# The third term of the shifted scores takes its operands on the partitions of k instead of those of q

## The chip, the cores and the metric

The kernel runs on the 8 cores of one Trainium2 chip, one image of the batch of 8 on each core, without any exchange between cores. The metric is device time in microseconds (us) of the slowest core. The engines are named as in the profile: PE (TensorE, the matmuls; PEld are its weight loads), DVE (VectorE), ACT (ScalarE), POOL (GpSimd) and SP (SyncE, whose queue issues DMAs here). Each engine runs its own instruction stream in program order and waits on semaphores for the others.

## The reference

```python
x = x + _L0_conv_ref(_gn(x), Wq, bq, Wk, bk, Wv, bv)   # attention along the width, q, k, v from 3x3 convolutions
x = x + _L1_conv_ref(_gn(x), w, b)                      # a scan over the width, 128 steps

def _L0_conv_ref(X, ...):
    q = _conv_same(X, Wq, bq); k = _conv_same(X, Wk, bk); v = _conv_same(X, Wv, bv)   # dilation 2
    scores = einsum('bhqf,bhkf->bhqk', q, k)
    return einsum('bhqk,bhkf->bhqf', softmax(scores, axis=-1), v)

def step(h, xcol):                # L1, from the last column to the first
    g = relu(conv_col(xcol + h) + b)      # 5 taps along the height
    return (g, g)
```

`x` is (8, 64, 128, 32) in float32: 64 image rows of 128 columns and 32 channels. Scores are formed for each image row: 128 x 128 with a contraction over 32 channels. `_gn` normalises each channel over height and width.

## The kernel before, in words

The attention works on groups of 8 image rows (`NG` = 8 groups, g = 0 to 7). For each group PE runs the convolution for q and k together (`conv_qk`, L1010, into 128 partitions by 512 columns), ACT takes it out of PSUM twice (`kk` in float16, `qk` in float32, L512 and L513), DVE copies `kk` to `qq` (L830), and POOL forms the low part `qkl = qk - qq` (L376). The 128 partitions are two halves j of 64, each with 32 partitions of q and then 32 of k. A product needs both of its factors on the same partitions, so SP moves rows from one set of 32 partitions to the other by DMA, two moves (j = 0, 1) of 32 KB at each step: the high rows of k onto the partitions of q in `kk` (L285, needs `qq_done`), the low rows of q onto the partitions of k in `qq` (L288, needs `qkl_done`), and the low rows of k onto the partitions of q in `kl` (L292). For the groups in `BY_POOL` = (0, 1, 7) the last pair is issued by POOL instead (L380), right behind the subtraction.

PE uses them twice. `scores` (L1036) forms the scores of high rows alone, from which DVE takes the row maximum (L847). `shifted_scores` forms the scores again in full and subtracts the maximum: 8 matmuls over 64 partitions, high k times high q plus high k times low q (L1065, waits for `ql_moved`); 8 matmuls over 32 partitions, low k times high q (L1071, waits in `k_lows_moved`); 8 that subtract the maximum (L1076). ACT then takes the exponential twice (`pt` in float32, `ph` in float16; L555 and L556, for the last three groups by halves in L559 and L560). The low part `pl = pt - ph` is formed by DVE (L853), and for the last groups by POOL (L411). `values` (L967) multiplies with v, DVE divides (L811), PE transposes back (L1107), DVE adds the residual (L803) and gathers statistics for the second normalisation.

The order on PE is written out in `step` (L1126): scores of g, convolution of g + 2, transposes of g - 2, shifted scores of g, the convolution for v of g + 1, values of g - 1. For group 0, `conv_qk(2)` runs ahead of `shifted_scores(0)`. After group 5 the rest is written out line by line: shifted scores of 6, scores of 7, transposes of 4, values of 5, shifted scores of 7, and so on. `values` of group 5 waits for one half of `pl` from DVE (`pl_done`) and for the other from POOL (`pl_pool`); POOL forms it at once behind its DMAs for group 7.

On SP all moves stand in one queue, in the order of the groups: `move(0)`, `move(1)`, and then `move(g + 2)` in step g. SP waits at each step, so whatever stands behind waits too. Then follow the stores of the scan. The scan (L1172 to L1265) is a chain of 128 steps between PE and DVE that begins when the second normalisation is known.

Of the kernel before, what the change touches and what calls it, by code (L numbers as in the profile page):

```python
# [34 lines left out]
P = 128  # L35
# [30 lines left out]
FILL_FROM = 6  # L66


BY_POOL = (0, 1, NG - 1)

def build(nc, x_rows, x_taps, w_conv, w_scan, bias_row, out):
    with ExitStack() as ctx:
        def sb(name, shape, dt=F32):
            return ctx.enter_context(nc.sbuf_tensor(name, shape, dt))
# [4 lines left out]
        def sem(name):  # L79
            return ctx.enter_context(nc.semaphore(name))  # L80
# [22 lines left out]
        kk = [sb(f"kk{s}", [P, TP * W], F16) for s in range(4)]  # L103
        qq = [sb(f"qq{s}", [P, TP * W], F16) for s in range(4)]
        qkl = [sb(f"qkl{s}", [P, TP * W], F16) for s in range(4)]
        kl = [sb(f"kl{s}", [P, TP * W], F16) for s in range(4)]
        vh = [sb(f"vh{s}", [P, 2 * TP, C + 1], F16) for s in range(2)]
        vl = [sb(f"vl{s}", [P, 2 * TP, C + 1], F16) for s in range(2)]

# [120 lines left out]

        xn_done = sem("xn_done"); xn1_ok = sem("xn1_ok"); hi0_rest = sem("hi0_rest"); hi_done = sem("hi_done"); lo_done = sem("lo_done")
        qk_mm = sem("qk_mm"); v_mm = sem("v_mm"); kk_done = sem("kk_done"); qk_done = sem("qk_done"); factors = sem("factors"); qk_factors = sem("qk_factors"); qkl_done = sem("qkl_done"); qk_scales = sem("qk_scales")
        qq_done = sem("qq_done"); k_moved = [sem(f"k_moved{s}") for s in range(4)]; ql_moved = [sem(f"ql_moved{s}") for s in range(4)]; kl_moved = [sem(f"kl_moved{s}") for s in range(4)]; kl_by_pool = [sem(f"kl_by_pool{i}") for i in range(len(BY_POOL))]
        v_done = sem("v_done"); s_mm = sem("s_mm"); max_done = sem("max_done"); shifted = sem("shifted")
        exp_done = sem("exp_done"); exp_half = sem("exp_half"); pl_done = sem("pl_done"); pl_pool = sem("pl_pool"); norm_first = sem("norm_first"); t_first = sem("t_first"); resid_first = sem("resid_first"); vh_done = sem("vh_done"); pv_mm = sem("pv_mm"); recip = sem("recip"); norm_done = sem("norm_done")
        t_mm = sem("t_mm"); resid = sem("resid"); bn2 = sem("bn2")
# [29 lines left out]
        @block.sync  # L266
        def _(sp):
            def load(g):
                sp.dma_start(raw[:, g].rearrange("p t w -> p (t w)"), x_taps[g]).then_inc(raw_in[g], 16)

            for q, cols in enumerate(pieces):
                piece = x_rows[P * cols.start:P * cols.stop].rearrange("(p w) -> p w", p=P)
                sp.dma_start(xo[:, cols], piece).then_inc(x_in[q], 16)
            sp.dma_start(wtb[:], w_conv).then_inc(w_in, 16)
            for g in range(NG):
                load(g)

            def move(g, s):  # L280
                q = [slice(2 * C * j, 2 * C * j + C) for j in range(2)]
                k = [slice(2 * C * j + C, 2 * C * (j + 1)) for j in range(2)]
                sp.wait_ge(qq_done, g + 1)
                for j in range(2):
                    sp.dma_start(kk[s][q[j]], kk[s][k[j]]).then_inc(k_moved[s], 16)  # L285
                sp.wait_ge(qkl_done, g + 1)
                for j in range(2):
                    sp.dma_start(qq[s][k[j]], qkl[s][q[j]]).then_inc(ql_moved[s], 16)  # L288
                if g in BY_POOL:
                    return  # L290
                for j in range(2):
                    sp.dma_start(kl[s][q[j]], qkl[s][k[j]]).then_inc(kl_moved[s], 16)  # L292


            sp.dma_start(wb[:].rearrange("p d f -> p (d f)"), w_scan).then_inc(wl_in, 16)
            sp.wait_ge(zeroed, 1)
            for row in (64, 96):
                sp.dma_start(b_row[row:row + 1, :], bias_row).then_inc(wl_in, 16)
            move(0, 0)
            move(1, 1)  # L300

            def step(g, s, quarter):
                if exists(g + 2):
                    move(g + 2, (s + 2) % 4)

            over_groups(sp, step)

            for chunk in range(NCH):
                if chunk < NCH - 1:

                    sp.wait_ge(out_done, chunk + 1)
                else:

                    sp.wait_ge(last_out, SETS)
                sp.dma_start(out[chunk], og[:, chunk % 2]).then_inc(stored[chunk % 2], 16)
            for s in range(2):

                sp.wait_ge(stored[s], 16 * (NCH // 2))

        @block.gpsimd  # L320
        def _(pool):
# [50 lines left out]
            def lo_qk(g, s):  # L372

                pool.wait_ge(qq_done, g + 1)
                pool.wait_ge(qk_done, g + 1)
                nc.gpsimd.tensor_tensor(qkl[s][:], qk[s % 2][:], qq[s][:], ALU.subtract).then_inc(qkl_done, 1)  # L376
                if g in BY_POOL:
                    pool.wait_ge(qkl_done, g + 1)
                    for j in range(2):
                        pool.dma_start(kl[s][2 * C * j:2 * C * j + C],  # L380
                                       qkl[s][2 * C * j + C:2 * C * (j + 1)]).then_inc(kl_by_pool[BY_POOL.index(g)], 16)

            for g in range(2):
                lo_qk(g, g)
# [579 lines left out]
        def _(pe):  # L964
# [74 lines left out]

            def k_lows_moved(g, s, quarter):
                if g in BY_POOL:
                    pe.wait_ge(kl_by_pool[BY_POOL.index(g)], 32)
                else:
                    pe.wait_ge(kl_moved[s], 32 * (quarter + (0 if s in BY_POOL else 1)))


            def shifted_scores(g, s, quarter):

                pe.wait_ge(ql_moved[s], quarter * 32 + 32)
                if g == NG - 2:
                    pe.wait_ge(exp_half, 1)
                    pe.wait_ge(qk_done, NG)
                elif g == NG - 1:
                    pe.wait_ge(exp_done, NG - 2)
                    pe.wait_ge(exp_half, 2)
                elif g >= 1:
                    pe.wait_ge(exp_done, g)
                else:  # L1060
                    pe.wait_ge(qk_done, 2)
                for tp in range(TP):
                    for j in range(2):
                        both, cols = slice(2 * C * j, 2 * C * (j + 1)), slice(W * tp, W * tp + W)
                        nc.tensor.matmul(shifted_bank(g, j)[:, tp, :], kk[s][both, cols], qq[s][both, cols],  # L1065
                                         start=(tp == 0), stop=False, skip_group_check=True)
                k_lows_moved(g, s, quarter)
                for tp in range(TP):
                    for j in range(2):
                        rows, cols = slice(2 * C * j, 2 * C * j + C), slice(W * tp, W * tp + W)  # L1070
                        nc.tensor.matmul(shifted_bank(g, j)[:, tp, :], kl[s][rows, cols], qq[s][rows, cols],  # L1071
                                         start=False, stop=False, skip_group_check=True)
                pe.wait_ge(max_done, g + 1)
                for j in range(2):
                    for tp in range(TP):
                        last = nc.tensor.matmul(shifted_bank(g, j)[:, tp, :], nmax[s % 2][:, j, tp:tp + 1].to_broadcast([P, P]), identb[:],  # L1076
                                                start=False, stop=(tp == TP - 1), skip_group_check=True)
                last.then_inc(shifted, 1)
# [242 lines left out]
```

## Time and profile before

| | |
|---|---|
| three runs | 136.75 us median (135.51 to 136.83) |
| the profiled execution: its own time | 136.12 us |
| its span, slowest core (core 6) | 134.2 us (all cores 132.9 to 134.2) |
| busy share of the span | PE 87%, DVE 74%, ACT 66%, POOL 33% |
| attention | up to about 62 us |
| scan | from about 67 us to the end |
| DMA queues | q1 (SP) 5332 packets, q0 (POOL) 192, q8 (instructions) 14 |

A kernel's own time is a little longer than the span of its slowest core, from the first to the last instruction (136.12 against 134.2 us). Times in the rows below are microseconds from the start of the span of core 6. A row of the timeline merges neighbours of one kind and gives their count (x2); what stands in square brackets is idle time of the engine just before, and what ended it. The chain of waits follows the work that ended last back from its end, and so shows which work set the time at each moment.

### The profile page before, as it was taken

To read this page: it belongs to the slowest core of one execution; us is meant where nothing else is said; L and a number is where in the kernel's file an instruction comes from. 1 tells how busy PE (TensorE), PEld (TensorE's weight loads), DVE (VectorE), ACT (ScalarE), POOL (GpSimd) and SP (SyncE) were. 2 spreads that over 40 slices of the span, in tenths; PEclk is the share of its full clock that TensorE was granted. 3 is DMA by queue.
4 is the path that set the end of the run, shared out by engine and by line. 5 is a ranking of instruction groups with operands and counts; after the bars stand their busy time and mean duration, and the time that the engine had idled before them with its cause. 6 is when DMAs were issued, how large, how long until landed. Compare 5 with 4: busy or idle time off the path is not lost.

```text
span 134.2 us, 4577 instructions; the slowest of 8 cores (132.9 to 134.2 us)
## 1 busy us (share of the span) xinstructions
PE 116.9 (87%) x1847; PEld 82.3 (61%) x1847; DVE 99.0 (74%) x406; ACT 89.1 (66%) x169; POOL 44.9 (33%) x81
## 2 busy tenths in 40 slices
PE   3968997999999999873289889899999999999981
PEld 1323453785876858662176567786877868677660
DVE  6868796469998898988755567777777777777762
ACT  4007897899996958792399979796958769332000
POOL 6911977308702308770141131313122121300200
PEclk9999999999999999997555555555555555555555
DMA  4999502211111112000000001000101010010101
GB/s 135 144 268 306 215 24 68 59 34 42 34 51 34 39 44 57 17 0 5 0 0 7 0 0 45 20 25 2 38 5 43 5 43 0 5 40 5 40 0 40
DMA packets 5544, 6.51 MB, mean 49 GB/s; under 512 B 1138, under 2 KB 3892, under 8 KB 5524
## 3 DMA queue, kind: packets, MB, share of 16 engines
q1 hardware_dynamic: 5332, 6.04, 16.2%
q8 instruction: 14, 0.23, 0.7%
q0 software_dynamic: 192, 0.20, 0.5%
q14 instruction: 6, 0.05, 0.1%
HBM read 3.57 MB, written 1.08 MB: 35 GB/s over the span
## 4 chain that ended last, share of the span: by engine, by line
PE 65%; DVE 13%; ACT 8%; DMA 7%; issue 3%; SPq 1%; POOL 1%; DVEq 0%; ACTq 0%; POOLq 0%
PE ps_qk L1010 8%; PE ps_t L1220 7%; PE ps_s L1220 7%; PE ps_v L967 6%; PE ps_o L1220 4%; DMA xo<-x_rows 4%; PE ps_v L1220 4%; PE ps_qk L1220 4%; PE ps_x L1220 4%; PE ps_o L967 3%; PE ps_t L1076 3%; DMA qq<-qkl 2%; PE ps_s L1173 2%; PE ps_t L1173 2%; PE ps_t L1065 2%
## 5 line engine op out<-in xcount | busy, mean ns | idle before, releaser
L376 POOL TENSOR_TENSOR qkl<-qk,qq 128x512 f16<-128x512 f32 x8 | 9.4, 1170 | 18.5 <-ACT qk L513 10.5
L607 ACT ACTIVATE res<-xo,wtb 64x128 f32<-64x128 f32 x16 | 8.2, 510 | 5.6 <-POOL og L444 5.5
L847 DVE TENSOR_REDUCE nmax<-ps_s 128x8 bf16<-128x1024 f32 x8 | 9.7, 1215 | 2.6 <-PE ps_s L1036 2.6
L979 PE MATMUL ps_s<-xl 128*128 128x512 f16 x28 | 9.2, 492 | 2.1 <-DVE xl L700 2.1
L577 ACT ACTIVATE xlh<-xo,affine 64x128 f16<-64x128 f32 x15 | 9.1, 604 | 1.4 <-DVE affine L696 1.1
L444 POOL TENSOR_TENSOR og<-og,res 128x264 f32<-128x264 f32 x7 | 5.2, 740 | 13.0 <-ACT og L618 12.9
L526 ACT ACTIVATE gst<-gst,eps 128x1 f32<-128x1 f32 x2 | 0.6, 296 | 12.6 <-DVE gst L672 12.6
L434 POOL TENSOR_TENSOR xrl<-xr,xrh 128x128 f16<-128x128 f32 x7 | 2.9, 420 | 17.8 <-ACT xr L577 17.8
L577 ACT ACTIVATE xl<-xo,affine 64x128 f32<-64x128 f32 x14 | 8.4, 602 | 0.2
L967 PE MATMUL ps_v<-wh,xh 128*128 128x64 f16 x96 | 8.1, 193 | 0.0
L967 PE MATMUL ps_v<-wh,xl 128*128 128x64 f16 x96 | 8.1, 193 | 0.0
L967 PE MATMUL ps_v<-wlo,xh 128*128 128x64 f16 x96 | 8.0, 193 | 0.0
L437 POOL TENSOR_TENSOR xll<-xl,xlh 128x136 f16<-128x136 f32 x7 | 3.1, 441 | 14.4 <-ACT xl L577 14.4
L853 DVE TENSOR_TENSOR pl<-pt,ph 128x1024 f16<-128x1024 f32 (+1 forms) x6 | 7.8, 1302 | 0.0
L512 ACT ACTIVATE kk<-ps_qk,bqk,scales 128x512 f16<-128x512 f32 x7 | 5.5, 781 | 3.3 <-PE ps_qk L1010 2.6
L979 PEld LDWEIGHTS ps_s<-xl 128*128 128x128 f16 x28 | 3.3, 125 | 6.7 <-issue 3.6
L411 POOL TENSOR_TENSOR pl<-pt,ph 128x512 f16<-128x512 f32 x5 | 5.8, 1161 | 1.7 <-ACT ph L560 1.7
L967 PE MATMUL ps_o<-vh,ph 128*128 128x33 f16 x64 | 5.8, 179 | 0.5 <-DVE pl L853 0.5
L795 DVE TENSOR_TENSOR xl<-xn,xh 128x512 f16<-128x512 f32 x8 | 6.0, 752 | 0.3 <-ACT xn L488 0.3
L555 ACT ACTIVATE pt<-ps_t,s_scale 128x1024 f32<-128x1024 f32 x5 | 5.6, 1122 | 0.7 <-PE ps_t L1076 0.7
L1010 PE MATMUL ps_qk<-xl,wh 128*128 128x512 f16 x21 | 5.7, 379 | 0.3 <-DVE xl L795 0.3
L967 PE MATMUL ps_o<-vl,ph 128*128 128x33 f16 x64 | 5.8, 178 | 0.0
(298 smaller groups left out, 446.5 us busy)
## 6 DMA issues: line engine op xcount, KB each, us to landing
raw<-x_taps SPq DMA_DIRECT2D x8, 256.0 KB, 8.3
out<-og SPq DMA_DIRECT2D x8, 132.0 KB, 1.8
xo<-x_rows SPq DMA_DIRECT2D x3, 256.0 KB, 3.0
kk<-kk SPq DMA_DIRECT2D x16, 32.0 KB, 1.9
qq<-qkl SPq DMA_DIRECT2D x16, 32.0 KB, 1.9
kl<-qkl SPq DMA_DIRECT2D x10, 32.0 KB, 1.9
wtb<-w_conv SPq DMA_DIRECT2D x1, 289.0 KB, 6.8
xo<-x_rows SPq DMA_DIRECT2D x2, 128.0 KB, 6.3
```

Of the source, the lines that this page charges most:

```text
L376: nc.gpsimd.tensor_tensor(qkl[s][:], qk[s % 2][:], qq[s][:], ALU.subtract).then_inc(qkl_done, 1)
L411: nc.gpsimd.tensor_tensor(pl[s][:, j], pt[s][:, j], ph[s][:, j], ALU.subtract).then_inc(pl_pool, 1)
L555: nc.scalar.activation(pt[s2][:], ps_t[:], ACT.Exp, scale=s_scale[:])
L577: return nc.scalar.activation(to, columns(frm, chunk, odd), ACT.Identity, bias=bi2[frm, 0:1], scale=sc2[frm, 0:1])
L607: nc.scalar.activation(late[to, :, t0:t0 + COLS], columns(frm, chunk, 1), ACT.Identity, bias=bv[frm])
L795: nc.vector.tensor_tensor(xl[s][:, :, DIL:DIL + W], xn[:, s % 2], xh[s][:, :, DIL:DIL + W], ALU.subtract).then_inc(lo_done, 1)
L847: nc.vector.tensor_reduce(nmax[s][:], ps_s[:], AX_X, ALU.max, negate=True).then_inc(max_done, 1)
L853: nc.vector.tensor_tensor(pl[s][:, halves], pt[s][:, halves], ph[s][:, halves], ALU.subtract).then_inc(pl_done, 1)
L967: last = nc.tensor.matmul(out_ap, lhsT, rhs, start=(n == 0), stop=(n == len(pairs) - 1))
L979: nc.tensor.matmul(ps_s[:, 0].rearrange("p t w -> p (t w)"), xl[3][:, 0, 0:P], xl[3][:, :, 0:W], start=True, stop=True)
L1010: last = nc.tensor.matmul(conv_bank(g), w_[:, d, for_qk], x_[s][:, :, DIL * d:DIL * d + W], start=(w_ is wh and x_ is xh and d == 0), stop ...
L1220: mm = nc.tensor.matmul(acc(n), w_[:, d, :], state[:, d:d + width], start=False, stop=last and d == 1, skip_group_check=True)
```

## The change

The third term, low k times high q, is formed on the partitions of k. There the low rows of k already lie in `qkl`, so they are read in place, and what is moved is the high rows of q, from `qq` to a new buffer `qh`. This move needs only `qq_done`, not the subtraction. SP issues it for all groups: for g = 1 to 7 between the moves of k and the moves of the low rows of q, for g = 0 behind the latter. POOL issues no DMA any more, and `BY_POOL`, `kl` and `k_lows_moved` are gone. The count of moves is the same, 6 for each group.

```diff
@@ move, on SP
                 sp.wait_ge(qq_done, g + 1)
                 for j in range(2):
                     sp.dma_start(kk[s][q[j]], kk[s][k[j]]).then_inc(k_moved[s], 16)
+                if g:
+                    for j in range(2):
+                        sp.dma_start(qh[s][k[j]], qq[s][q[j]]).then_inc(qh_moved[s], 16)
                 sp.wait_ge(qkl_done, g + 1)
                 for j in range(2):
                     sp.dma_start(qq[s][k[j]], qkl[s][q[j]]).then_inc(ql_moved[s], 16)
-                if g in BY_POOL:
-                    return
-                for j in range(2):
-                    sp.dma_start(kl[s][q[j]], qkl[s][k[j]]).then_inc(kl_moved[s], 16)
+                if not g:
+                    for j in range(2):
+                        sp.dma_start(qh[s][k[j]], qq[s][q[j]]).then_inc(qh_moved[s], 16)
@@ lo_qk, on POOL
                 nc.gpsimd.tensor_tensor(qkl[s][:], qk[s % 2][:], qq[s][:], ALU.subtract).then_inc(qkl_done, 1)
-                if g in BY_POOL:
-                    pool.wait_ge(qkl_done, g + 1)
-                    for j in range(2):
-                        pool.dma_start(kl[s][2 * C * j:2 * C * j + C],
-                                       qkl[s][2 * C * j + C:2 * C * (j + 1)]).then_inc(kl_by_pool[BY_POOL.index(g)], 16)
@@ shifted_scores, on PE
-                k_lows_moved(g, s, quarter)
+                pe.wait_ge(qh_moved[s], quarter * 32 + 32)
                 for tp in range(TP):
                     for j in range(2):
-                        rows, cols = slice(2 * C * j, 2 * C * j + C), slice(W * tp, W * tp + W)
-                        nc.tensor.matmul(shifted_bank(g, j)[:, tp, :], kl[s][rows, cols], qq[s][rows, cols],
+                        rows, cols = slice(2 * C * j + C, 2 * C * (j + 1)), slice(W * tp, W * tp + W)
+                        nc.tensor.matmul(shifted_bank(g, j)[:, tp, :], qkl[s][rows, cols], qh[s][rows, cols],
                                          start=False, stop=False, skip_group_check=True)
```

On SP, the queue for groups 0 and 1 stood like this before (`kk<-kk` moves high rows of k, `qq<-qkl` low rows of q):

```order
L285 DMA kk<-kk 32x512 [waits qq_done]
L285 DMA kk<-kk 32x512
L288 DMA qq<-qkl 32x512 [waits qkl_done]
L288 DMA qq<-qkl 32x512
L285 DMA kk<-kk 32x512 [waits qq_done]
L285 DMA kk<-kk 32x512
L288 DMA qq<-qkl 32x512 [waits qkl_done]
L288 DMA qq<-qkl 32x512
```

and stands like this now (`qh<-qq` moves high rows of q):

```order
L284 DMA kk<-kk 32x512 [waits qq_done]
L284 DMA kk<-kk 32x512
L290 DMA qq<-qkl 32x512 [waits qkl_done]
L290 DMA qq<-qkl 32x512
L293 DMA qh<-qq 32x512 x2
L284 DMA kk<-kk 32x512 [waits qq_done]
L284 DMA kk<-kk 32x512
L287 DMA qh<-qq 32x512 x2
L290 DMA qq<-qkl 32x512 [waits qkl_done]
L290 DMA qq<-qkl 32x512
```

For group 0 the pair for the third term, which POOL issued beside SP, now follows as a fifth and sixth issue on SP; for group 1 a pair stands between the two pairs that were there.

On POOL, the end of the attention (subtractions for groups 5 to 7, then the low parts of the exponentials of groups 5 to 7) stood like this before:

```order
L376 TENSOR_TENSOR qkl<-qk,qq 128x512 [waits qk_done,qq_done] x3
L380 DMA kl<-qkl 32x512 [waits qkl_done]
L380 DMA kl<-qkl 32x512
L411 TENSOR_TENSOR pl<-pt,ph 128x512 [waits pv_mm,exp_half] x2
L411 TENSOR_TENSOR pl<-pt,ph 128x512 [waits pv_mm,exp_done]
L411 TENSOR_TENSOR pl<-pt,ph 128x512 [waits pv_mm,exp_half]
L411 TENSOR_TENSOR pl<-pt,ph 128x512 [waits pv_mm,exp_done]
```

and stands like this now:

```order
L377 TENSOR_TENSOR qkl<-qk,qq 128x512 [waits qk_done,qq_done] x3
L407 TENSOR_TENSOR pl<-pt,ph 128x512 [waits pv_mm,exp_half] x2
L407 TENSOR_TENSOR pl<-pt,ph 128x512 [waits pv_mm,exp_done]
L407 TENSOR_TENSOR pl<-pt,ph 128x512 [waits pv_mm,exp_half]
L407 TENSOR_TENSOR pl<-pt,ph 128x512 [waits pv_mm,exp_done]
```

Two DMA issues are gone from between the last subtraction and the first low part.

## Rows read from the trace of the kernel before

**Rows 1.** The chain of waits: start us, us, what.

```profile
...
19.61 2.98 DMA qq<-qkl
...
22.64 0.40 PE ps_t L1065 x8
23.03 0.33 PE ps_t L1071 x8
...
27.34 0.33 PE ps_t L1065 x8
...
53.15 1.67 DVE pl L853
...
54.87 0.77 PE ps_o L967 x24
...
```

**Rows 2.** One stretch: length, busy PE, PEld, DVE, ACT, POOL, PEclk, DMA, GB/s.

```profile
22.60:52.40 29.80, 29.77 (x583) 21.55 (x585) 24.48 (x42) 26.39 (x39) 11.23 (x13) 1.00 0.16 45
```

**Rows 3.** PE in order of time, start of group 0 and before values of 5.

```profile
22.64 0.40 PE L1065 MATMUL ps_t<-qq,kk 64*128 64x128 f16 x8 [0.92 <-DMA qq<-qkl]
...
53.91 0.44 PE L1107 MATMUL ps_x<-ident,on 128*128 128x128 f32 x2
```

**Rows 4.** SP's issues in order of time: start us, us, line, count.

```profile
19.06 0.51 SPq L288 DMA_DIRECT2D qq<-qkl  x1
...
19.61 1.71 SPq L288 DMA_DIRECT2D qq<-qkl  x1
...
21.36 1.22 SPq L285 DMA_DIRECT2D kk<-kk  x2
...
22.63 1.22 SPq L288 DMA_DIRECT2D qq<-qkl  x2
...
25.16 1.22 SPq L288 DMA_DIRECT2D qq<-qkl  x2
...
48.32 1.65 SPq L292 DMA_DIRECT2D kl<-qkl  x1
...
50.10 1.14 SPq L285 DMA_DIRECT2D kk<-kk  x2
51.74 1.14 SPq L288 DMA_DIRECT2D qq<-qkl  x2
```

**Rows 5.** The view of tile qq, the moves' time from issue to landing.

```profile
DMA to landing us min/median/max: 1.8/1.9/3.6
```

**Rows 6.** DMA issues on the page: KB each, median us to landing.

```profile
kl<-qkl POOLq DMA_DIRECT2D x6, 32.0 KB, 1.8
```

**Rows 7.** DMA queues on the page: packets, MB, share of 16 engines' span.

```profile
q8 instruction: 14, 0.23, 0.7%
```

**Rows 8.** Short stretches, columns as in the stretch view above.

```profile
19.65:19.85 0.20, 0.20 (x2) 0.00 (x0) 0.20 (x3) 0.20 (x2) 0.20 (x1) 1.00 0.40 82
...
55.30:55.45 0.15, 0.15 (x13) 0.15 (x10) 0.15 (x1) 0.15 (x1) 0.15 (x1) 1.00 0.39 109
```

**Rows 9.** POOL in order of time.

```profile
19.34 1.22 POOL L380 DMA_DIRECT2D kl<-qkl  x2 [0.31 <-POOL qkl L376]
...
22.03 1.01 POOL L380 DMA_DIRECT2D kl<-qkl  x2 [0.29 <-POOL qkl L376]
...
52.02 1.05 POOL L380 DMA_DIRECT2D kl<-qkl  x2 [0.30 <-POOL qkl L376]
53.08 1.17 POOL L411 TENSOR_TENSOR pl<-pt,ph 128x512 f16<-128x512 f32 x1
```

**Rows 10.** DVE's subtraction pl by form: count, busy us, mean ns.

```profile
L853 DVE TENSOR_TENSOR pl<-pt,ph 128x1024 f16<-128x1024 f32 x5 | 6.1, 1215 | 0.0
...
L853 DVE TENSOR_TENSOR pl<-pt,ph 128x512 f16<-128x512 f32 x1 | 1.7, 1739 | 0.0
```

**Rows 11.** ACT in order of time: the first halves of ph, groups 5 and 6.

```profile
51.05 0.68 ACT L560 ACTIVATE ph<-ps_t,s_scale 128x512 f16<-128x512 f32 x1
...
54.34 0.68 ACT L560 ACTIVATE ph<-ps_qk,s_scale 128x512 f16<-128x512 f32 x1
```

More of the change, by code:

```diff
@@ L66 @@
 FILL_FROM = 6
-BY_POOL = (0, 1, NG - 1)
 def build(nc, x_rows, x_taps, w_conv, w_scan, bias_row, out):
@@ L105, in build @@
         qkl = [sb(f"qkl{s}", [P, TP * W], F16) for s in range(4)]
-        kl = [sb(f"kl{s}", [P, TP * W], F16) for s in range(4)]
+        qh = [sb(f"qh{s}", [P, TP * W], F16) for s in range(4)]
         vh = [sb(f"vh{s}", [P, 2 * TP, C + 1], F16) for s in range(2)]
@@ L232, in build @@
         qk_mm = sem("qk_mm"); v_mm = sem("v_mm"); kk_done = sem("kk_done"); qk_done = sem("qk_done"); factors = sem("factors"); qk_factors = sem("qk_factors"); qkl_done = sem("qkl_done"); qk_scales = sem("qk_scales")
-        qq_done = sem("qq_done"); k_moved = [sem(f"k_moved{s}") for s in range(4)]; ql_moved = [sem(f"ql_moved{s}") for s in range(4)]; kl_moved = [sem(f"kl_moved{s}") for s in range(4)]; kl_by_pool = [sem(f"kl_by_pool{i}") for i in range(len(BY_POOL))]
+        qq_done = sem("qq_done"); k_moved = [sem(f"k_moved{s}") for s in range(4)]; ql_moved = [sem(f"ql_moved{s}") for s in range(4)]; qh_moved = [sem(f"qh_moved{s}") for s in range(4)]
         v_done = sem("v_done"); s_mm = sem("s_mm"); max_done = sem("max_done"); shifted = sem("shifted")
@@ L1038, in scores @@
                 last.then_inc(s_mm, 1)
[L1042 to L1046, printed above, removed]
             def shifted_scores(g, s, quarter):
```

## The prediction

> **What bounds the kernel now.** I read the chain of waits first, since the change touches DMAs and a DMA costs only where somebody waits for it last. In it one move stands behind PE's start on the shifted scores of group 0: the low rows of q, from 19.61 to 22.59 us [rows 1]. From 22.64 us on, the chain is PE alone for 30 us, and the stretch view says the same: PE is busy 29.77 of the 29.80 us up to 52.40 us [rows 2]. So no move of groups 1 to 6 costs anything today, and an earlier one gains nothing. At the end of the attention the chain leaves PE for DVE: the subtraction `pl` of group 5 runs from 53.15 for 1.67 us, and PE's values of group 5 start behind it at 54.87 us [rows 1]. What follows, to the start of the scan, hangs on that point, and the scan itself is untouched. There are thus two places to price: the start of group 0 and the end of the attention.
>
> **Group 0.** Removed from POOL are two issues (1.22 us) [rows 9] that nobody waited for: PE started L1071 at 23.03 us, directly behind the 0.33 to 0.40 us of L1065 [rows 1, 3]. Added to SP are two issues behind the low rows of q, at the slot where the moves of k for group 1 stood before: from 21.36, 1.22 us for the pair [rows 4]. The second thus starts at 21.36 + 0.63 = 21.99 us. With 1.9 us to landing [rows 5] it lands at 23.9 us. PE wants it at 23.03 us. That is a new wait of 0.87 us, with some 0.05 us to wake up **+0.92 us**, and by rows 2 nothing behind it absorbs it: all of it arrives at 52.40 us. The bounds: below nothing is added if the pair lands by 23.03 us, above 1.7 us more is added if it takes the 3.6 us of the slowest move [rows 5]. I take the median, since the slot is one that ran smoothly.
>
> The slot is so late because the second move of low q took SP 1.71 us to issue, where a pair otherwise takes 1.14 to 1.22 us [rows 4]. Does that stall stay? It could be POOL's DMAs beside it, which go away: they run from 19.34 us [rows 9]. Against that, POOL's DMAs at 22.03 and 52.02 us stand beside SP's pairs of 1.22 and 1.14 us, and SP stalls for 1.65 us at 48.32 us with no DMA of POOL near [rows 4, 9]. What stands beside the stall is something else: at 19.65 to 19.85 us DMA engines are busy for 0.40 x 16 x 0.20 = 1.28 us with 82 GB/s x 0.20 us = 16.4 KB [rows 8], and 0.23 MB over 14 packets of the instruction queue is 16.4 KB each [rows 7]. So one instruction packet holds one DMA engine for 1.28 us, and SP's issue waits behind it. I assume that such a packet comes at a point of an engine's program, and PE's program, much the longest, is as long as before up to this point. So I take it that the stall stays.
>
> The Trainium skill, page "Runtime: NRT & Kernel Launch", section "Instruction fetch mechanics", says that a sequencer fetches its program in blocks of 16 KiB by its own DMA queue and that the crossing is mostly hidden. The trace agrees on the size; by "hidden" the stall would be POOL's and would go, and the sum would be the one of the second rival below.
>
> The Trainium skill, page "DMA: Bandwidth & Descriptors", section "Specifications", gives about 1 us to the first byte for a DMA issued by GpSimd and about 0.6 us from the sync queue; by that the new move would land 0.4 us sooner and the group 0 term be an estimated 0.5 us. Here POOL's moves land in 1.8 us and SP's in 1.9 us [rows 5, 6], so the measurement decides and I give nothing for the change of queue.
>
> **Groups 1 to 6.** Each pair costs SP about 1.2 us, and low q now stands one pair later in its group. The tightest is group 1. Its low q moves to the slot at 25.16 us; the second starts at 25.79 and lands at 27.7 us. PE wants it at 27.34 us today [rows 1] and 0.92 us later, 28.26 us, with the new wait. Cover is 0.5 us, and if it fails, PE waits by as much. In later groups SP waits for work. The wait on `qh` is over before the one on low q, since `qh` is issued first. The matmuls keep count and size. Zero.
>
> **End of the attention.** All times here are those of before; the 0.92 us moves them all alike. POOL was free at 52.02 - 0.30 = 51.72 us, and issued DMAs for 1.05 us before its own half of `pl` at 53.08 us, 1.17 us long [rows 9]. DVE's half of `pl` lies beside it and takes 1.74 us; a whole `pl`, of twice the size, takes 1.215 us alone, so a half alone is 0.61 us [rows 10]. DVE thus waits until POOL ends at 54.25 us and then works. Without the issues POOL's half starts when its input is there, at 51.05 + 0.68 = 51.73 us [rows 11], and ends at about 53.0 us, before DVE reaches its own at 53.15 us. DVE then ends at 53.76 us instead of 54.82 us. That is 1.06 us earlier, but what is late next takes half of it. PE ends its transposes at 53.91 + 0.44 = 54.35 us [rows 3], so the values of group 5 start at about 54.3, 0.55 us earlier, and end at 55.1 us. The shifted scores of group 7 need the first half of `ph` of group 6, done at 54.34 + 0.68 = 55.02 us [rows 11], and low q of group 7. The latter now stands behind the new pair: moves of k from 50.10 for 1.14, the pair to about 52.5, the second low q at 53.15, landed at 55.05 us [rows 4, 5]. Three things come together at 55.0 to 55.1 us, against 55.63 us before (54.87 + 0.77). **-0.55 us.** The bounds: -1.06 us if PE could follow DVE at once, 0 if one of the three is 0.5 us later.
>
> **Sum.** 136.12 + 0.92 - 0.55 = 136.5 us for the profiled execution. Its time lies 0.63 us under the median of the three runs (136.75 us), so on the median's footing it is 137.1 us. I forecast the middle, **136.8 us**: no change that can be told, since a measurement of this kernel tells about 1% (1.37 us; the three runs alone span 1.0%).
>
> **Rivals.**
> - *Low q of group 7 comes too late (slower).* Its last move lands at 55.05 us, and an instruction packet comes while PE runs the values of group 5: at 55.30 us, 0.39 x 16 x 0.15 = 0.94 us long [rows 8]. With these values 0.55 us earlier the packet comes at about 54.75 us, 0.3 us ahead of the landing. If it catches a part of the move, that part lands like the slowest one, 3.6 us after issue instead of 1.9 us [rows 5]: PE starts 1.7 us later than forecast. It decides once the packet starts before the data have passed, which needs a shift of some 0.2 us. Time: 136.5 + 1.7 = 138.2 us. For it: the two times are that close, and the metric is the slowest of 8 cores. Against it: most of a move's data pass well before it is told landed. Chance 0.17.
> - *The stall on SP goes with POOL's DMAs (faster).* Low q of group 0 is issued at 19.61 for 0.6 us and lands at 21.5 us, so that PE starts without its idle 0.92 us, at 21.72 us [rows 3]. Then `qh` binds: its second move starts at 20.9 and lands at 22.8 us, against 23.03 us before, -0.2 us. With the end, -0.75 us: 135.4 us. Against it are the stalls that have no DMA of POOL beside them. Chance 0.13.
> - *The end gains nothing*, because DVE's long half has another cause than POOL, or another wait takes its place: 136.12 + 0.92 = 137.0 us. For it: three waits come within 0.1 us. Chance 0.12.
> - *The forecast*: 0.58.
>
> **Range and chances.** From 135.4 us (the second rival) to 138.2 us (the first at its price); outside lie the second rival's lower half, the upper part of the first on the median's footing, and runs that spread. Faster by over 1% needs more than any case gives but a part of the second rival with both bounds in its favour: 0.06. Slower by over 1%: nearly all of the first rival and a little of the third, 0.18. Within 1%: 0.76.
>
> **What the profile will show.** Right: PE idle of about 0.9 us before the third term of group 0, ended by the DMA of `qh`; SP's second low q of group 0 still at about 1.7 us; DVE's half of `pl` for group 5 at about 0.6 us, POOL's half ended before it; values of group 5 some 0.4 us later than before on the whole. Wrong: PE idle ahead of the shifted scores of group 7, ended by low q (first rival); no slow issue on SP and no idle in group 0 (second); a `pl` of 1.7 us still (third). Any idle of PE in groups 1 to 6 would show the cover there as too thin.

## The result and the profile after

The change makes the kernel slower: 141.35 us (median of five runs, 139.67 to 142.67), against 136.75 us for the kernel before in the same rounds (median of five, 135.51 to 138.86). The ratio is **1.031, 95% interval 1.026 to 1.037**. The ratios, here and below, leave out executions that lie over 1.5% above the fastest of their kernel or in which one die is over 1% longer than the other at a lower clock: of the change two of five, the profiled one among them, and of the kernel called both early five of twelve. The forecast was 136.8 us with a range up to 138.2 us; the time lies above it, and above the slower rival's price.

The readings below come mainly from core 3 (136.9 us; 133.3 us before), with core 5, the slowest (139.6 us; 133.9 us before), beside it; what is told of them shows on both dies.

PE in order of time on core 3, the rows that answer to [rows 3] (start us, us, what; idle before it and what ended that):

```profile
21.45 0.40 PE L1054 MATMUL ps_t<-qq,kk 64*128 64x128 f16 x8 [0.71 <-DMA qq<-qkl]
22.71 0.40 PE L1060 MATMUL ps_t<-qh,qkl 32*128 32x128 f16 x8 [0.86 <-DMA qh<-qq]
...
56.30 0.23 PE L1054 MATMUL ps_t<-qq,kk 64*128 64x128 f16 x1 [1.62 <-DMA qq<-qkl]
```

The first wait was there before. The second, 0.86 us ahead of the third term (now L1060), and the third, 1.62 us ahead of the shifted scores of group 7, are new. The chain of waits of core 3 shows both moves, which answers to [rows 1]:

```profile
18.62 1.50 SPq L290
20.16 0.58 SPq L293
20.78 1.88 DMA qh<-qq
22.71 0.40 PE ps_t L1060 x8
23.10 0.55 PE ps_t L1065 x8
23.65 1.05 PE ps_v L963 x36
24.70 0.33 PE ps_s L1032 x8
25.03 2.05 PE ps_qk L1006 x9
...
52.86 3.39 DMA qq<-qkl
57.25 0.54 PE ps_t L1065 x4
57.79 0.43 PE ps_qk L1065 x4
58.22 1.90 PE ps_v L963 x36
```

SP's second low q of group 0 (L290) still takes 1.50 us to issue, `qh` stands behind it and lands in 1.88 us, as forecast. At the end the last low q of group 7 takes 3.39 us to land instead of 1.9. And a third thing is to be read here: the convolution for v (L963, 36 matmuls) takes 1.05 us at 23.65 and 1.90 us at 58.22. The windows (columns as in [rows 2]) say why:

```profile
54.00:54.02 0.02, 0.02 (x5) 0.02 (x4) 0.02 (x1) 0.02 (x1) 0.00 (x0) 1.00 3.48 819
...
54.04:54.45 0.41, 0.41 (x22) 0.41 (x20) 0.41 (x1) 0.41 (x2) 0.00 (x0) 1.00 0.25 75
55.10:55.40 0.30, 0.00 (x0) 0.00 (x0) 0.30 (x2) 0.30 (x2) 0.30 (x1) 1.00 0.06 7
...
24.40:27.40 3.00, 3.00 (x38) 1.48 (x36) 2.32 (x3) 2.97 (x6) 0.00 (x0) 1.00 0.19 55
57.00:59.90 2.90, 2.90 (x50) 2.72 (x45) 0.00 (x0) 1.59 (x3) 0.39 (x2) 0.50 0.00 0
```

In the first row 819 GB/s x 0.02 us are 16.4 KB, and 3.48 x 16 x 0.02 = 1.11 us: an instruction packet that starts at 54.0 us and holds one DMA engine until 55.1 us. A view counts a packet where it starts, hence the share over 1. Beside it, at 54.04 to 54.45 us, pass about 30 KB (75 GB/s x 0.41 us) of the 32 KB of the last move of low q of group 7, issued at 52.86 us. Behind it, at 55.10 to 55.40 us, follow about 2 KB more (7 GB/s x 0.30 us), the rest of that move, and the move is told landed at 56.25 us. The last row shows the granted clock: 0.50 (the 1.2 GHz level) from 57.0 to 59.9 us, where it was 1.00 before the change. On core 5 the same happens at the start as well. Two windows and the chain of core 5:

```profile
24.40:27.40 3.00, 3.00 (x43) 2.17 (x40) 0.71 (x1) 3.00 (x4) 0.00 (x0) 0.50 0.19 55
58.60:62.80 4.20, 3.81 (x60) 3.42 (x61) 0.30 (x1) 1.60 (x3) 0.96 (x2) 0.50 0.00 0
```

```profile
24.30 1.81 PE ps_v L963 x36
26.11 0.54 PE ps_s L1032 x8
26.64 2.60 PE ps_qk L1006 x9
...
55.02 3.92 DMA qq<-qkl
```

Against 1.05, 0.33 and 2.05 us for the same three pieces on core 3 these are 0.76 + 0.21 + 0.55 = 1.52 us. Five of the eight cores (0, 2, 4, 5, 6) show the lower clock at 23 to 28 us, cores 1, 3 and 7 don't, though their waits are as long (0.86 to 0.89 us); and seven of the eight (all but core 2) show it again from 56.6 to 58.8 us on, where it came at 60 us or later before.

The pieces of `pl` are as forecast. Tile `pl` on core 3 (duration min/median/max) and POOL in order of time, to be held against [rows 10] and [rows 9]:

```profile
L849 DVE TENSOR_TENSOR pl<-pt,ph x6: 681/1216/1217, 26.2 to 52.8; 128x1024 f16<-128x1024 f32 x5, 128x512 f16<-128x512 f32 x1
...
51.54 1.16 POOL L407 TENSOR_TENSOR pl<-pt,ph 128x512 f16<-128x512 f32 x1
```

From the start of the group-0 shifted scores on, core 3 and core 5 add up like this (start times of the same lines before and after):

| stretch | core 3: before, after | core 5: before, after |
|---|---|---|
| shifted scores of 0 to their third term | 0.33, 1.26: +0.93 | 0.33, 1.25: +0.92 |
| to values of 5 | 31.90, 31.22: -0.68 | 31.90, 32.74: +0.84 (-0.68 + 1.52 of lower clock) |
| to shifted scores of 7 | 0.70, 2.37: +1.67 | 0.71, 2.90: +2.19 |
| to the second normalisation | 10.80, 12.16: +1.36 | 10.81, 12.76: +1.95 |
| scan | 68.1, 68.5: +0.4 | 67.4, 67.8: +0.4 |

The scan varies by as much between cores of one run (67.4 to 68.1 us before); I make nothing of its 0.4 us. The third row is the wait for low q of group 7. The fourth is the lower clock behind it: on core 3 the convolution for v takes 0.85 us more and the terms that subtract the maximum (L1065, 0.54 + 0.43 us, 0.55 us for the eight at full clock) 0.42 us more, 1.27 of the 1.36 us. Core 2, the one core without the lower clock there, takes 10.8 us from the shifted scores of 7 to the second normalisation (10.7 before). On core 5 the two stretches at the lower clock make about 1.52 + 1.95 = 3.5 us of the 5.7 us by which it is longer than before.

### The profile page after: what moved, and what is told of

Read it like the earlier page. It is cut to its first block, busy times and chain, and to the rows that moved or that the text cites. A ratio compares the mean times of both kernels' runs of the same rounds, so it can differ in the third digit from the quotient of the medians.

```text
span 139.6 us, 4577 instructions; the slowest of 8 cores (136.8 to 139.6 us)
## 1 busy us (share of the span) xinstructions
PE 115.5 (83%) x1847; PEld 81.3 (58%) x1847; DVE 94.0 (67%) x406; ACT 89.7 (64%) x169; POOL 41.1 (29%) x75
## 4 chain that ended last, share of the span: by engine, by line
PE 55%; DVE 16%; DMA 9%; ACT 8%; SPq 5%; issue 5%; POOL 1%; DVEq 0%; ACTq 0%; POOLq 0%
PE ps_qk L1006 6%; PE ps_v L963 6%; PE ps_s L1209 6%; PE ps_t L1209 5%; DMA xo<-x_rows 4%; DVE gr_hi L920 4%; DVE gl_hi L920 4%; PE ps_v L1209 3%; PE ps_o L1209 3%; PE ps_qk L1209 3%; PE ps_x L1209 3%; DMA qq<-qkl 3%; PE ps_t L1065 2%; PE ps_o L963 2%; SPq L290 2%
## 5 line engine op out<-in xcount | busy, mean ns | idle before, releaser
L963 PE MATMUL ps_v<-wh,xl 128*128 128x64 f16 x96 | 8.8, 205 | 0.0
L963 PE MATMUL ps_v<-wh,xh 128*128 128x64 f16 x96 | 8.8, 204 | 0.0
L963 PE MATMUL ps_v<-wlo,xh 128*128 128x64 f16 x96 | 8.8, 204 | 0.0
L849 DVE TENSOR_TENSOR pl<-pt,ph 128x1024 f16<-128x1024 f32 (+1 forms) x6 | 6.9, 1149 | 0.0
L799 DVE SCALAR_TENSOR_TENSOR xo<-ps_x,unscale_v,xo 128x256 f32<-128x256 f32 x7 | 3.4, 479 | 4.6 <-PE ps_x L1096 4.6
L963 PEld LDWEIGHTS ps_v<-wh,xh 128*128 128x128 f16 x96 | 5.7, 106 | 0.6 <-DVE wlo L780 0.5
L963 PE MATMUL ps_o<-vh,ph 128*128 128x33 f16 x64 | 6.0, 183 | 0.0
```

Source lines behind the costliest of these rows:

```text
L849: nc.vector.tensor_tensor(pl[s][:, halves], pt[s][:, halves], ph[s][:, halves], ALU.subtract).then_inc(pl_done, 1)
L963: last = nc.tensor.matmul(out_ap, lhsT, rhs, start=(n == 0), stop=(n == len(pairs) - 1))
```

## The experiments

Ratios are to the kernel before on the same chip. "Late" means behind the wait at group 7, "early" behind the one at group 0.

| kernel | moves of `qh` | ratio (95%) |
|---|---|---|
| the change | all on SP | 1.031 (1.026 to 1.037) |
| start by POOL | group 0 by POOL | 1.011 (1.006 to 1.017) |
| end by POOL | group 7 by POOL | 1.011 (1.005 to 1.017) |
| three by POOL | groups 0, 1, 7 by POOL | 0.998 (0.995 to 1.002) |
| group 0 first | on SP, ahead of low q for group 0 too | 1.023 (1.016 to 1.029) |
| low q of 7 first | group 0 by POOL, group 7 on SP behind low q | 1.013 (1.010 to 1.017) |
| fill 0 / fill 7 / fill both | as the change, PE kept busy in the waits | 1.030 / 1.028 / 1.021 |
| start by POOL, fill 7 | group 0 by POOL, PE kept busy at 7 | 1.011 (1.007 to 1.014) |
| shift | as the change, PE's program 45 matmuls longer | 1.018 (1.013 to 1.023) |
| both early | 0 by POOL, 7 by POOL ahead of the subtraction | 0.994 (0.991 to 0.998) |
| both early, shift | both | 0.998 (0.995 to 1.002) |

**Undo one end at a time.** `BY_POOL` names the groups whose `qh` POOL issues behind its subtraction and SP leaves out, (0,) for the start, (7,) for the end and (0, 1, 7) for three; PE waits on their semaphores.

```diff
+BY_POOL = (0,)
                 nc.gpsimd.tensor_tensor(qkl[s][:], qk[s % 2][:], qq[s][:], ALU.subtract).then_inc(qkl_done, 1)
+                if g in (0,):
+                    pool.wait_ge(qkl_done, g + 1)
+                if g in (0,):
+                    for j in range(2):
+                        pool.dma_start(qh[s][2 * C * j + C:2 * C * (j + 1)], qq[s][2 * C * j:2 * C * j + C]).then_inc(qh_by_pool[BY_POOL.index(g)], 16)
```

Start by POOL:

> The changed kernel, but the high rows of q of group 0 are moved by POOL behind its subtraction, as the low rows of k were before; groups 1 to 7 stay on SP. Theory A (two waits, each followed by a stretch at the lower clock): PE has the third term of group 0 directly behind the first (0.33 us instead of 1.26 us), no granted clock of 0.5 at 23 to 28 us on any core, and from the first to the last shifted scores about 33.5 us on all cores instead of 35 us on five of them; the end still waits for low q of group 7 for 1.6 us or more. About 138.2 us. Theory B (nearly all of the loss arises at the end of the attention): as slow as the change, about 140.5 us. Theory C (the start alone matters): as the kernel before, about 136 us.

End by POOL:

> The changed kernel, but the high rows of q of group 7 are moved by POOL behind its subtraction, as the low rows of k were before; groups 0 to 6 stay on SP. Theory A: the wait of 0.9 us at the third term of group 0 stays, and on some cores the clock falls there; low q of group 7 lands before PE wants it, DVE's half of pl takes 1.74 us again. About 138.5 us. Theory B (the end holds nearly all): about 137 us, 0.9 us over the kernel before. Theory C (the start alone): as slow as the change, about 140.5 us.

Three by POOL:

> The changed kernel with the moves of groups 0, 1 and 7 issued by POOL behind its subtractions, as before: what is left of the change is the third term on the partitions of k and, for groups 2 to 6, the early moves. Theory A: both waits are gone, 136 us, no difference from the kernel before that can be told. Rival (the third term itself is dearer on the partitions of k, or the early moves disturb groups 2 to 6): over 137.5 us, and longer than 32.6 us from the first to the last shifted scores.

With the start by POOL the third term follows 0.33 us behind the first on all cores and no core has the early lower clock; the wait at 7 stays (33.5 to 34.1 us from the third term of 0 to the shifted scores of 7, instead of 32.6). With the end by POOL it is the reverse: the wait at the third term stays (0.55 to 0.89 us), two cores (0 and 4) still show the early lower clock, and low q of 7 is in time; the end is 0.2 us later than before on the other six (32.8 instead of 32.6 us), as DVE's half of `pl` takes 0.2 us longer. DVE's half of `pl` shows POOL's part in it. The tile `pl` with the end by POOL, then with three by POOL, both core 3:

```profile
L855 DVE TENSOR_TENSOR pl<-pt,ph x6: 1215/1216/1932, 26.0 to 52.6; 128x1024 f16<-128x1024 f32 x5, 128x512 f16<-128x512 f32 x1
```

```profile
L852 DVE TENSOR_TENSOR pl<-pt,ph x6: 1215/1216/1749, 25.2 to 51.8; 128x1024 f16<-128x1024 f32 x5, 128x512 f16<-128x512 f32 x1
```

The half takes 1.93 and 1.75 us as soon as POOL's issues stand ahead of POOL's own half, and 0.68 us without. On every core of these runs where the two halves overlap, DVE's ends 0.55 to 0.56 us behind POOL's, which fits the forecast's reading that it waits until POOL ends. With three by POOL everything is as before (32.6 us on all cores) though the third term runs on the partitions of k. So the new operands and the early moves of groups 2 to 6 cost nothing; the whole loss comes from the two ends. (Group 1 is POOL's here; in the change itself no core has PE idle for over 0.25 us between the third term of group 0 and the shifted scores of 7.) Each end undone takes off 2 points of the 3.1.

**What holds `qh` of group 0.** Two ways to bring it sooner: ahead of low q on SP, or with the instruction packet elsewhere. For the second, 7 of the 19 warm matmuls ahead of the kernel were dropped and 52 narrow ones added, which compute nothing that is used; every later block of PE's program is thereby fetched 45 matmuls earlier. The two edits, in this order:

```diff
-                if g:
+                if g in (0, 1, 2, 3, 4, 5, 6, 7):
                     for j in range(2):
                         sp.dma_start(qh[s][k[j]], qq[s][q[j]]).then_inc(qh_moved[s], 16)
...
-                if not g:
-                    for j in range(2):
-                        sp.dma_start(qh[s][k[j]], qq[s][q[j]]).then_inc(qh_moved[s], 16)
```

```diff
-WARM = (19, 4, 5)
+WARM = (12, 4, 5)
             keep_warm(WARM[0])
+            for _ in range(52):
+                nc.tensor.matmul(ps_s[:, 0, 0, 0:16], xl[3][:, 0, 0:P], xl[3][:, 0, 0:16], start=True, stop=True)
```

> The changed kernel with the high rows of q of group 0 on SP ahead of low q, as for the other groups. Theory A with the instruction packet as the cause of SP's slow issue: SP issues the pair while POOL still subtracts, the slow issue ends at the same time as before (0.37 us behind the packet's end), low q lands as before, PE has no wait at the third term; the end as in the change: about 138.2 us. Rival (the slow issue is a fixed price of that position in the queue): low q comes 1.2 us later, PE waits as long as in the change, at the first term instead of the third: about 140.5 us.

> The changed kernel with the same moves in the same order; of the 19 matmuls at PE's start 7 are left out and 52 of 16 columns put in, so that PE's program is 45 matmuls longer ahead of group 0, and its instruction packets come 45 matmuls sooner. Theory A with the instruction packet as the cause of both waits: the slow issue leaves low q of group 0, which lands at about 21.5 us; the third term waits until about 22.8 us; low q of group 7 lands 1.9 us after its issue; no early stretch at the lower clock; about 135.5 us, though no move stands elsewhere in the queue. Rival (the added place in SP's queue is the cause, the packet a bystander): both waits stay and the time is 140 to 141 us.

Group 0 first: SP and PE in order of time on core 5, then the same of the shifted program on core 4.

```profile
19.01 2.68 SPq L290 DMA_DIRECT2D qq<-qkl  x2
...
23.03 0.40 PE L1051 MATMUL ps_t<-qq,kk 64*128 64x128 f16 x8 [2.11 <-DMA qq<-qkl]
```

```profile
17.93 1.14 SPq L290 DMA_DIRECT2D qq<-qkl  x2
...
20.52 0.40 PE L1054 MATMUL ps_t<-qq,kk 64*128 64x128 f16 x8
21.67 0.40 PE L1060 MATMUL ps_t<-qh,qkl 32*128 32x128 f16 x8 [0.75 <-DMA qh<-qq]
```

With `qh` first, the stalled pair is low q all the same (2.68 us for two issues), a slot later, and PE waits 2.11 us for it (1.20 to 1.72 us on the other cores; the two waits of the change add up to 1.53 to 2.01 us): the wait only moves to the first term, as the rival had it. The ratio, 1.023, lies between the two expectations; three cores instead of five show the early lower clock. With the program shifted, the same pair goes in 1.14 us and PE has no idle time ahead of the first term, POOL's issues being absent in both. So the stall of SP belongs to the place in PE's program, not to POOL. But `qh` as the last pair still costs 0.71 to 0.76 us on all cores: nearly all of the new wait (0.86 to 0.89 us) is the place in the queue, and the stall makes the wait ahead of the first term, which was there before. The shift is no remedy, and its theory missed the time (about 135.5 us expected, ratio 1.018 measured). On four cores the altered start shows a granted clock of 0.50, beginning at 9 to 11 us. At the end the packet now meets pairs a little earlier in the queue: six cores wait 0.6 to 1.1 us for low q of group 7, and core 0 waits 1.5 us for high k.

**What the lower clock costs.** Fillers are matmuls of 512 columns whose values nobody reads, placed where PE waited: 4 and 4 at group 0, 7 ahead of the shifted scores of 7.

```diff
+            def filler(count, after):
+                pe.wait_ge(max_done, after)
+                for _ in range(count):
+                    nc.tensor.matmul(ps_s[:, 0].rearrange("p t w -> p (t w)"), wh[:, 0, for_qk], xh[0][:, :, 0:W], start=True, stop=True)
             def shifted_scores(g, s, quarter):
+                if g == 0:
+                    filler(4, 1)
+                if g == NG - 1:
+                    filler(7, NG)
```

The second filler(4, 1) stands ahead of the wait for `qh`. At group 0 alone, at group 7 alone, at both, and at group 7 with group 0 by POOL:

> The changed kernel with 4 matmuls of 512 columns, whose results nobody uses, ahead of the shifted scores of group 0 and 4 ahead of its third term, so that PE works where it waited. Theory A with idle PE as the cause of the lower clock: low q and high q land as in the change and PE's third term starts no sooner, but no core has a granted clock of 0.5 between 20 and 30 us, and from the third term of group 0 to the shifted scores of group 7 all cores take about 33.5 us instead of 35 us on most: about 139 us, 1.5 us less than the change. Rival (the clock falls for another reason than PE's idle time): the stretch at 0.5 stays, 140.5 us.

> The change with the same moves, and 7 unread matmuls of 512 columns more on PE ahead of the shifted scores of group 7 only. Theory (each longer idle time of PE has a price of its own in lower clock behind it): no clock of 0.5 at 56 to 60 us, the stretch from the shifted scores of 7 to the second normalisation takes 10.4 to 10.8 us instead of 11.6 to 12.8, cores with 0.5 at about 24 us are left, ratio 1.018 to 1.025. Rival (the clock has no price in the time of the slowest core, the waits are all): ratio 1.028 to 1.034.

> The change with the same moves, and unread matmuls of 512 columns in all the places where PE waited: 4 and 4 at group 0, 7 ahead of the shifted scores of group 7. Theory (waits and lower clock are two costs): no clock of 0.5 before 59 us on any core, the third term of group 0 0.97 us later than before, 33.9 us from there to the shifted scores of 7 (1.3 us more than before), 10.4 to 10.8 us behind them, so 2.3 us in all: ratio 1.014 to 1.020; against the change's 1.031 the clock is then worth 1.1 to 1.7 %. Rival (the waits are all): ratio 1.026 to 1.034.

> The change with group 0's high rows of q moved by POOL (as in the run that gave 1.011), and 7 matmuls of 512 columns more on PE, whose values nobody reads, just ahead of the shifted scores of group 7, where PE waited for low q for 1.6 to 2.1 us. Theory (the wait is one cost, and PE's idle time brings a second one, a lower granted clock behind it): the wait ends at the same time, PE is busy through it, no core falls to 0.5 at 55 to 60 us, the convolution for v behind it takes 1.05 us instead of up to 1.9 us, and what is left is the wait alone, 1.0 to 1.6 us over the version whose low q is in time: ratio 1.003 to 1.008. Rival (the lower clock at 55 to 60 us has nothing to do with the idle time): the clock falls all the same and the ratio stays at 1.011 or more.

Windows with both filled, core 3, in the stretches that stand above for the change:

```profile
24.40:27.40 3.00, 3.00 (x41) 1.57 (x37) 2.18 (x2) 2.97 (x5) 0.00 (x0) 1.00 0.18 53
57.00:59.90 2.90, 2.90 (x86) 2.67 (x80) 0.47 (x1) 1.71 (x3) 0.67 (x2) 1.00 0.00 0
```

All eight cores are at 1.00 in both stretches, though low q and `qh` are no earlier: the third term is 0.97 us later than before, the shifted scores of 7 come 33.96 to 34.08 us behind it (32.6 before), the second normalisation 10.4 to 10.8 us behind these. The time falls from 1.031 (1.026 to 1.037) to 1.021 (1.018 to 1.024). So in these executions PE's idle time, and not a transfer, brings the lower clock, and by this run it is worth about 1 point, 1.4 us. The other 2.1 are the waits and what the fillers add to them: the cores of the change without the early lower clock (1, 3 and 7) have the shifted scores of 7 at 33.4 to 33.8 us. My range for this run ended at 1.020: the two waits of core 3 are 0.97 + 1.36 = 2.3 us, and 0.021 x 135.6 = 2.9 us were measured; 0.6 us stay unplaced. Filling one wait alone gained next to nothing (1.030 at group 0, where a gain of 1.5 us was expected; 1.028 at group 7, where 1.018 to 1.025 was expected). In the profiled execution one core in eight with a lower clock at the other end sets the time: with group 7 filled, core 3 alone took 139.1 us, with 0.50 at 25.2 to 28.6 us (and at 11.6 to 15.0 us), the other seven 134.8 to 136.0 us. Group 7 filled with group 0 by POOL is no faster than without (both 1.011), though 1.003 to 1.008 was expected. Its clock stays at 1.00 behind the wait on all cores, but the 7 fillers can themselves end later than low q lands (33.96 to 34.09 us on all cores, where it was 33.5 to 34.1 us without them), and 33.96 - 32.60 = 1.36 us are 1.0 point by themselves. What the lower clock costs at the end alone is thus not shown by this pair.

**Whether the place in the queue or the packet makes the end late.** On SP, low q of group 7 ahead of `qh` of group 7, group 0 by POOL (the edit against start by POOL):

```diff
-                if g in (1, 2, 3, 4, 5, 6, 7):
+                if g in (1, 2, 3, 4, 5, 6):
                     for j in range(2):
                         sp.dma_start(qh[s][k[j]], qq[s][q[j]]).then_inc(qh_moved[s], 16)
                 sp.wait_ge(qkl_done, g + 1)
                 for j in range(2):
                     sp.dma_start(qq[s][k[j]], qkl[s][q[j]]).then_inc(ql_moved[s], 16)
+                if g in (7,):
+                    for j in range(2):
+                        sp.dma_start(qh[s][k[j]], qq[s][q[j]]).then_inc(qh_moved[s], 16)
```

> The change with group 0's high rows of q moved by POOL, and on SP the low rows of q of group 7 ahead of its high rows. Theory (the wait at the end comes from low q standing one pair later, where an instruction packet meets it): low q of group 7 is issued at about 51.7 as before the change, lands by 54 us, PE has no idle time ahead of the shifted scores of group 7, the second normalisation comes 10.3 to 10.8 us behind them, DVE's half of pl stays at 0.7 us, and the ratio is 0.990 to 1.000. Rival (the packet meets whatever pair is second): the high rows land at 55.5 to 57 us, PE waits 0.5 to 1.5 us ahead of the third term of group 7, and the ratio is 1.004 to 1.011.

Of core 1 the packet's window, two pieces of the chain, and PE in order of time:

```profile
53.25:53.30 0.05, 0.05 (x9) 0.05 (x6) 0.05 (x1) 0.05 (x2) 0.00 (x0) 1.00 1.26 348
```

```profile
52.39 2.92 DMA qh<-qq
...
56.58 1.92 PE ps_v L969 x36
```

```profile
54.01 0.21 PE L1060 MATMUL ps_t<-qq,kk 64*128 64x128 f16 x1 [0.22 <-ACT ph L562]
...
55.35 0.22 PE L1069 MATMUL ps_t<-qh,qkl 32*128 32x128 f16 x1 [0.95 <-DMA qh<-qq]
```

The theory falls here; the rival holds, and its ratio was even a little low. Low q is in time now (PE starts 32.2 us behind the third term of 0, on all eight cores, released by ACT), but the packet at 53.25 us meets whichever pair was issued last, 52.39 us, and that one lands in 2.92 us. PE waits 0.95 us here, up to 1.5 us on other cores, only one block of eight matmuls further on, and the convolution for v behind it takes 1.92 us again. What decides is that SP has a third pair for group 7, which is still in flight when the packet comes; before the change it had two.

**Both ends early.** POOL issues `qh` of 0 behind its subtraction, and `qh` of 7 ahead of it, for which `qq_done` is enough; groups 1 to 6 stay on SP.

```diff
                 pool.wait_ge(qq_done, g + 1)
+                if g in (7,):
+                    for j in range(2):
+                        pool.dma_start(qh[s][2 * C * j + C:2 * C * (j + 1)], qq[s][2 * C * j:2 * C * j + C]).then_inc(qh_by_pool[BY_POOL.index(g)], 16)
                 pool.wait_ge(qk_done, g + 1)
```

> The changed kernel with the high rows of q moved by POOL for group 0 (behind the subtraction, as in the first run) and for group 7 ahead of the subtraction, in POOL's idle time; groups 1 to 6 on SP. Theory A (two waits, each followed by a lower clock): no wait at the third term of group 0; low q of group 7 is issued some 0.6 us later than before the change and lands before the instruction packet; DVE's half of pl takes 0.7 us instead of 1.74 us, so the values of group 5 start about 0.5 us sooner: 0.3 to 0.6 us faster than the kernel before, about 135.5 us. Rival (the end has no slack: an early half of pl always brings the packet into low q): 137.5 us, as in the first run.

With the shift as well:

> The moves of the first kernel of this set (POOL for group 0 and, ahead of the subtraction, for group 7) with the 45 matmuls more at PE's start. Theory A: low q of group 0 is issued without the slow issue and PE starts the shifted scores of group 0 without its idle 0.6 to 0.9 us; with the end as in that kernel 1.2 to 1.5 us faster than the kernel before, about 134.7 us; the packet may instead fall on low q of group 7, then about 136 us. Rival (packets don't matter): 135.5 us, as that kernel.

Both early undoes the loss. Its interval is the only one below 1 (0.994, 0.991 to 0.998), but over all twelve executions its median is 135.60 us, against 135.70 us for the kernel before: that it is faster than that kernel is not shown. With the shift the ratio is 0.998, the intervals overlap, and the 1.2 to 1.5 us that were expected did not come; five cores show 0.50, beginning at 9 to 12 us. Tile `pl` and POOL on core 1:

```profile
L855 DVE TENSOR_TENSOR pl<-pt,ph x6: 1212/1215/1217, 25.2 to 51.8; 128x1024 f16<-128x1024 f32 x5, 128x512 f16<-128x512 f32 x1
...
49.11 1.06 POOL L376 DMA_DIRECT2D qh<-qq  x2 [3.92 <-DVE qq L832]
50.17 1.19 POOL L378 TENSOR_TENSOR qkl<-qk,qq 128x512 f16<-128x512 f32 x1
51.29 1.18 POOL L413 TENSOR_TENSOR pl<-pt,ph 128x512 f16<-128x512 f32 x1
```

The issues fill time in which POOL waited for its input, POOL's half of `pl` starts at 51.29 us, DVE's half takes 1.21 us (0.7 was expected) and again ends 0.56 us behind POOL's, and the shifted scores of 7 come 32.2 us behind the third term of 0 on seven cores, 0.4 us less than before. There the packet starts 1.51 to 1.69 us behind the issue of the last low q, whose data pass at 1.2 to 1.5 us. On the eighth (core 2) it starts at 1.02 us and meets low q here too, and the stretch is 33.3 us, so the margin is thin.

## Why the prediction was wrong, point by point

- **Group 0, +0.92 us: right.** The new wait is 0.86 us on core 3 and 0.86 to 0.89 us on all cores (+0.92 to 0.96 us with the wake-up), SP's slow issue stayed (1.50 us), and the shift shows that it hangs on the place in PE's program; that without it 0.71 to 0.76 us of the wait remain shows that the place in the queue is the larger part. On the instruction packets the Trainium skill's page "Runtime: NRT & Kernel Launch", section "Instruction fetch mechanics", has the crossing of a block mostly hidden; here it shows in the kernel's own moves, with 1.11 us of one DMA engine, an issue of 1.50 us and, at group 7, a landing of 3.39 us.
- **Groups 1 to 6, zero: right.** No core of the change has PE idle there, and the stretch is 32.6 us on all cores with the early moves and the ends undone.
- **End, `pl`: right, and what stood behind it too, up to values of 5.** DVE's half is 0.68 us (0.61 forecast), values of 5 come 0.68 us sooner relative to the third term (0.55 forecast). Where low q is in time the shifted scores of 7 gain 0.40 us, as ACT's `ph` comes last, one of the three that I had named.
- **End, low q of group 7: wrong, the step that failed.** The forecast took 1.9 us to landing; 3.39 us on core 3 and 3.92 us on core 5 were measured. The first rival described just this, with the packet ahead of the data, and I gave it 0.17 on the argument that most of a move's data pass well before it is told landed. They do, but the landing waits for the last of them: 30 of the 32 KB passed 1.2 to 1.5 us behind the issue, and 2 KB stood behind the packet. What I had wrong is when the packet comes. I put it at 54.75 us, 1.60 us behind the issue at 53.15 us and just behind the data; it came 1.05 to 1.25 us behind the issue on seven cores, ahead of the data or among the first of them. The forecast issue itself was met (30.15 us behind the third term on core 3, 30.12 forecast). The time of the packet was taken from one window of one core, while on core 3 after the change it comes 0.1 us behind the first of values of 5 (54.01 against 53.93 us), against 55.30 - 54.87 = 0.4 us in the rows before [rows 1, 8]; why it moved against these values stays open. On core 6 it starts only 1.75 us behind the issue and the move is late all the same (3.76 us), so its start alone does not decide either. All eight cores were caught: PE waits 1.41 to 2.15 us.
- **A term that no case had: the clock.** All prices were durations at full clock. The new idle time of PE was followed by stretches at 0.50, worth 1.52 us early on core 5 and 1.36 us late on core 3, and by the run with both waits filled about 1 point of the 3.1. Hence even the first rival's 138.2 us was too low. The Trainium skill's page "TensorE: Matmul & The Clock Gate", section "HAM oscillation — how this bites in real kernels", tells of a kernel whose PE waits for its transfers and runs the work behind each wait at the low level; the run with both waits filled agrees (1.021 instead of 1.031).
- **The other two rivals.** The stall did not go with POOL's DMAs; the end did not just gain nothing, it lost.

The sum as measured on core 3: +0.93 for the start, -0.68 for values of 5, +1.67 for low q of 7, +1.36 for the clock behind it, 3.3 us ahead of the scan. What decides which cores have the early lower clock, with waits of the same length, stays open.

## What to carry to other kernels

A move that is shifted back in a queue should be priced against the time at which its data pass on every DMA engine, and against the earliest and latest time of an instruction packet over all cores, not against one row; here it was enough to let POOL issue the two critical pairs, the one of group 7 in time in which it waited (0.994 of the kernel before, a gain that all executions together do not show). Price a new wait of the matmul engine by itself and, apart from it, by the work behind it at the low clock level: here some 2 points and 1 point. When the slowest of eight cores is the metric, removing the low clock behind one of two such waits (1.030, 1.028) shows little until the other is gone as well (1.021).

## What the runs showed of the hardware

- One 16.4 KB instruction packet holds one DMA engine for 0.9 to 1.6 us (1.11 us on core 3), and a 32 KB move of which 2 KB stand behind it there lands 2.9 to 3.9 us after its issue instead of 1.9; the packet meets whichever pair is in flight then.
- SP's issue stalls beside such a packet (1.50 us; 1.14 us for the whole pair once the packet is moved away), with POOL's DMAs and without.
- PE idle for 0.9 to 2.2 us was followed by a granted clock of 0.50 on some cores and not on others; with matmuls in the same gaps it was 1.00 on all.
